# A grouped convolution over 4 phases by 32 channels, with the tile turned on VectorE instead of TensorE

### What does this kernel compute?

```python
# x (64, 32, 512); K = 9 taps, 4 groups of 8 channels; the sequence (32) is the channel axis
h = conv1d(x, weight, padding=4, groups=4) + (cond @ c_weight.T)[:, :, None] + bias[None, :, None]
q, k, v = (dequant_matmul(h, qw, scales) ...)      # 32 query heads, 8 key/value heads of 128
x = x + dequant_matmul(softmax(rope(q) @ rope(k).T / sqrt(128), causal) @ v, qw_o, scales_o)
x = x + ffn_with_lora(mix_by_experts(x, cond))     # small network on cond gives the mixing weights
```

### What does the change do?

The convolution's contraction now runs over 4 phases (position modulo 4) by 32 channels of x, and its output over 4 phases by 32 channels too: three shifts of a 128x128 matrix that the host prepares. x is loaded once instead of in four copies, and all 16 tiles have a place of their own. In the first eight tiles (ALONE) x and matrix are split in a high and a low part in float32r by ScalarE, GpSimd and VectorE, and three() makes three products of each shift. VectorE adds the bias and turns the tile in 32x32 blocks in SBUF. The order of the small network's parts between the tiles changes a little.

```diff
-FOLD = 4
-RAW = 4
+PHASES = 4
+ALONE = 8
+        convw_part = [wo[:, FOLDS * P * j:FOLDS * P * (j + 1)] for j in range(2)]
+        x_part = [[part[:, XW * s:XW * (s + 1)] for s in range(3)] for part in (ctx_hi, ctx_lo)]
+        h_turned = [acc[:, 7264:7776], acc[:, 0:512]]
+        LOADS = ((0, 1), (1, 4), (4, 8), (8, 12), (12, 16))
...
+            def raw_low(t):                                     # GpSimd
+                pool.wait_ge(raw_hi_ok, t + 1)
+                nc.gpsimd.tensor_tensor(x_part[1][t % 3], raw[t], f32(x_part[0][t % 3]), ALU.subtract).then_inc(raw_ok, 1)
+            for t in range(ALONE):
+                raw_low(t)
+                if t >= 5:
+                    take_qk(0, t - 5)
...
-            def bias_h(t, s):                                   # ScalarE
-                act.wait_ge(conv_done, t + 1)
-                act.wait_ge(cbias_ok, 4)
-                used(act, ht_done, t - 1)
-                nc.scalar.activation(h_tile[s], (q_bank[s] if t < 2 * RAW else s_bank)[:, :], ACT.Identity,
-                                     bias=cbias[:, bass.ds(t, 1)]).then_inc(h_ok, 1)
+            def raw_high(t):
+                loaded(act, t)
+                used(act, conv_done, t - 2)
+                nc.scalar.activation(x_part[0][t % 3], raw[t], ACT.Identity).then_inc(raw_hi_ok, 1)
+            act.wait_ge(convw_in, 16)
+            nc.scalar.activation(convw_part[0], convw, ACT.Identity).then_inc(convw_hi_ok, 1)
+            raw_high(0)
+            raw_high(1)
+            for t in range(ALONE):
+                if t + 2 < ALONE:
+                    raw_high(t + 2)
+                hT_high(t)
...
+            def bias_h(t):                                      # VectorE
+                dve.wait_ge(conv_done, t + 1)
+                dve.wait_ge(cbias_ok, 1)
+                used(dve, ht_done, t - 1)
+                nc.vector.tensor_tensor(h_tile[t % 2] ..., conv_bank(t) ..., cbias ... .to_broadcast([P, BPT, P]), ALU.add)
+            def turn_h(t):
+                dve.wait_ge(h_ok, t + 1)
+                used(dve, hT_ok, t - 1)
+                nc.vector.transpose(h_turned[t % 2], h_tile[t % 2]).then_inc(ht_done, 1)
+            between = {3: att_less_max, 4: att_rows, 5: ratios, 6: att_turned, 7: att_spread}
+            for t in range(ALONE):
+                bias_h(t)
+                if t:
+                    hT_low(t - 1)
+                turn_h(t)
+                if t in between:
+                    between[t]()
...
-                for k in range(FOLDS):                          # TensorE
-                    for b in range(BPT):
-                        first = b * XW + k * FOLD
-                        last = nc.tensor.matmul(dst[b * SEQ:(b + 1) * SEQ, :], convw[:, k * 32:(k + 1) * 32],
-                                                raw[r][:, first:first + HID], start=k == 0, stop=k == FOLDS - 1)
+                if t < ALONE:
+                    wide = [x_part[j][t % 3].rearrange("p (b x) -> p b x", b=BPT) for j in range(2)]
+                    last = three(dst, [([part[:, g * P:(g + 1) * P] for part in convw_part],
+                                        [part[:, :, g:g + P] for part in wide]) for g in range(FOLDS)])
+                else:
+                    window = raw[t].rearrange("p (b x) -> p b x", b=BPT)
+                    for g in range(FOLDS):
+                        last = nc.tensor.matmul(dst, convw[:, g * P:(g + 1) * P], window[:, :, g:g + P],
+                                                start=g == 0, stop=g == FOLDS - 1)
-            def turn_h(t, s):
-                pe.wait_ge(h_ok, t + 1)
-                    turn(q_bank[2 + s], h_tile[s]).then_inc(ht_done, 1)
```

More of the change, by code:

```diff
@@ L9 @@
+import itertools
 from contextlib import ExitStack
@@ L36 @@
 XW = HID + 2 * PAD
-FOLD = 4
-FOLDS = -(-TAPS // FOLD)
-RAW = 4
+PHASES = 4
+XP = XW // PHASES
+FOLDS = -(-(TAPS + PHASES - 1) // PHASES)
+ALONE = 8
 MIX = 8
@@ L79, in build @@
         wo_land = sb("wo_land", [P, BPT * XW])[:, :]
-        convw = sb("convw", [P, FOLDS * 32])[:, :]
+        convw = sb("convw", [P, FOLDS * P])[:, :]
         wo = sb("wo", [P, REP * HID], F32R)
@@ L89, in build @@
         mixw = sb("mixw", [P, TILES, SEQ])
-        cbias = sb("cbias", [P, TILES])
+        cbias = sb("cbias", [P, BATCH])
         mbias = sb("mbias", [P, TILES])
@@ L106, in build @@
         ident = con[:, IDN:IDN + 128]
-        h_tile = [acc[:, 7168 + 512 * s:7680 + 512 * s] for s in range(2)]
-        LAYERS, SPREADS = FOLDS * 8 + BATCH + 3 * P + 3 + 2 * MIX, P + MIX * BATCH
+        convw_part = [wo[:, FOLDS * P * j:FOLDS * P * (j + 1)] for j in range(2)]
+        x_part = [[part[:, XW * s:XW * (s + 1)] for s in range(3)] for part in (ctx_hi, ctx_lo)]
+        h_tile = [acc[:, 6240 + 512 * s:6752 + 512 * s] for s in range(2)]
+        h_turned = [acc[:, 7264:7776], acc[:, 0:512]]
+        LAYERS, SPREADS = BATCH + 3 * P + 3 + 2 * MIX, P + MIX * BATCH
         o = 1024
         su = {}
-        for name, rows, n in (("taps", P, FOLDS * 8), ("condT", P, BATCH), ("w0", P, 128), ("w1", P, 128),
+        for name, rows, n in (("condT", P, BATCH), ("w0", P, 128), ("w1", P, 128),
                               ("w2", P, MIX), ("cwT", P, 128), ("b0", P, 1), ("b1", P, 1), ("fb", P, 1),
@@ L121, in build @@
         layers, spreads = work[:, 1024:1024 + LAYERS], work[0:MIX, 1024 + LAYERS:1024 + LAYERS + SPREADS]
-        raw = [acc[:, r * BPT * XW:(r + 1) * BPT * XW] for r in range(RAW - 1)]
-        raw.append(wo_land)
+        raw = [acc[:, XW * t:XW * (t + 1)] if t < 12 else wo_land[:, XW * (t - 12):XW * (t - 11)]
+               for t in range(TILES)]
+        LOADS = ((0, 1), (1, 4), (4, 8), (8, 12), (12, 16))
         loraA = wo_land[:, 0:REP * HID]
@@ L153, in build @@
         con_in, set_in = sem("con_in"), sem("set_in")
-        x_in = [sem(f"x_in{r}") for r in range(RAW)]
+        x_in = [sem(f"x_in{g}") for g in range(len(LOADS))]
         su_pe, su_act, su_dve = sem("su_pe"), sem("su_act"), sem("su_dve")
-        cbias_ok, convw_ok = sem("cbias_ok"), sem("convw_ok")
+        cbias_ok, convw_in = sem("cbias_ok"), sem("convw_in")
         mix_ok = sem("mix_ok")
+        convw_hi_ok, convw_ok, raw_hi_ok, raw_ok = (sem(n) for n in ("convw_hi_ok", "convw_ok", "raw_hi_ok", "raw_ok"))
         conv_done, h_ok, ht_done, hT_hi_ok, hT_ok = (sem(n) for n in
@@ L212, in z_before, with conv_bank, loaded, of_tile @@
             return {6: 4, 7: 5}.get(i, i - 1)
-        def ktn(ap):
-            return ap.rearrange("p (k t n) -> p k t n", k=KT, t=1)
+        def conv_bank(t):
+            return q_bank[t % REP] if t < ALONE else (v_bank, s_bank)[t % 2]
+        def loaded(eng, t):
+            eng.wait_ge(x_in[[first <= t < end for first, end in LOADS].index(True)], 16)
+        def of_tile(part, t):
+            return part[:, :].rearrange("p (k t b o) -> p k t b o", k=KT, t=TILES, b=BPT)[:, :, t, :, :]
+        def turned_h(t):
+            return h_turned[t % 2].rearrange("p (b k o) -> p k b o", b=BPT, k=KT)
         def used(eng, signal, count):
@@ L245, in _, with load_x @@
             sp.dma_start(con[:, :], a["con"]).then_inc(con_in, 16)
[L247 to L255, removed]
+            def load_x(g):
+                first, end = LOADS[g]
+                to = acc[:, XW * first:XW * end] if end <= 12 else wo_land[:, 0:XW * (end - first)]
+                sp.dma_start(to, a["x_phases"][:, XW * first:XW * end]).then_inc(x_in[g], 16)
+            load_x(0)
+            load_x(1)
+            sp.wait_ge(x_in[0], 16)
+            sp.dma_start(scale[:, :, :].rearrange("p c k -> p (c k)"), a["scales"]).then_inc(scale_in, 16)
+            load_x(2)
+            sp.wait_ge(x_in[1], 16)
             def load(g, c):
@@ L262, in load_wo @@
                 sp.dma_start(wo_land[:, 0:REP * HID].bitcast(I32), a["wo"][g, :, :]).then_inc(wo_in, 16)
+            for c in range(CHUNKS):
+                load(0, c)
+            load_x(3)
+            load_x(4)
             sp.dma_start(wo_scale[:, :], a["wo_scale"]).then_inc(wo_scale_in, 16)
[L265 to L275, removed]
             def load_qk(g):
@@ L326, in _ @@
             load_wo(0)
+            sp.wait_ge(hT_ok, TILES)
             load_xT(0)
@@ L475, in body @@
                     sine_q(n + 1, h)
-            take_qk(0, *range(QK))
+            def raw_low(t):
[5 more added lines that the diff above has]
+                    take_qk(0, t - 5)
+            take_qk(0, 3, 4)
             take_wv(0)
@@ L557, in _ @@
         def _(act):
+            act.dma_start(convw, a["convw"]).then_inc(convw_in, 16)
             act.dma_start(layers, a["layers"]).then_inc(con_in, 16)
@@ L572, in exp_att, with hT_high @@
                 nc.scalar.activation(su["att"], su["att"], ACT.Exp).then_inc(su_act, 1)
-            def bias_h(t, s):
-                act.wait_ge(conv_done, t + 1)
-                act.wait_ge(cbias_ok, 4)
-                used(act, ht_done, t - 1)
```

(153 more changed lines are left out.)

### What does the profiler show before the change?

How to read it: one execution, slowest core, us unless ns; L and a number is a source line. 1 busy time by engine, 2 the same in 40 slices (tenths; PEclk the granted TensorE clock), 3 DMA queues, 4 the chain that set the end, 5 groups by cost and what they waited for, 6 DMA issues and landing times. The chain is left out here.

```text
span 877.6 us, 17925 instructions
## 1 busy us (share of the span) xinstructions
PE 859.6 (98%) x6758; PEld 667.3 (76%) x6758; DVE 665.3 (76%) x1022; ACT 657.9 (75%) x1098; POOL 589.1 (67%) x473
## 2 busy tenths in 40 slices
PE   9998899999999999999999999999999999899998
PEld 4355678888888888888888888888888888677776
DVE  2723888888888888888888888888888888877644
ACT  4476778888888888888898889888988898762341
POOL 1224877887788778877887688868886766661342
PEclk9999999999999999999999999999999999999999
DMA  9953532212121202121212121213121111421112
GB/s 372 363 169 120 163 117 75 80 37 68 27 83 33 74 23 84 35 72 24 86 37 72 26 85 37 74 25 85 37 73 25 26 25 25 161 86 49 60 50 72
DMA packets 30628, 70.94 MB, mean 81 GB/s; under 512 B 4248, under 2 KB 10152, under 8 KB 26960
## 3 DMA queue, kind: packets, MB, share of 16 engines
q1 hardware_dynamic: 30240, 69.41, 25.3%
q10 hardware_dynamic: 304, 0.40, 0.1%
HBM read 48.30 MB, written 4.20 MB: 60 GB/s over the span
## 5 line engine op out<-in xcount | busy, mean ns | idle before, releaser
L957 DVE SCALAR_TENSOR_TENSOR acc<-bank,wo_scale,acc 128x512 f32<-128x512 f32 x512 | 369.8, 739 | 65.5 <-PE bank L1255 63.3
L602 ACT ACTIVATE bank<-bank,scale 128x512 f32<-128x512 f32 x384 | 236.9, 660 | 40.7 <-PE bank L1212 32.8
L1211 PE MATMUL bank<-hT_hi,w 128*128 128x512 f32 x640 | 258.6, 404 | 1.6 <-DVE hT_lo L818 1.6
L1212 PE MATMUL bank<-hT_lo,w 128*128 128x512 f32 x640 | 250.1, 391 | 0.0
L1254 PE MATMUL bank<-ctx_hi,wo 128*128 128x512 f32 x496 | 195.3, 394 | 2.3 <-DVE acc L957 1.9
L1255 PE MATMUL bank<-ctx_lo,wo 128*128 128x512 f32 x496 | 193.9, 391 | 0.0
L425 POOL TENSOR_TENSOR work<-work,con 128x512 f32<-128x512 f32 x128 | 174.5, 1373 | 9.6 <-DVE work L910 2.5
L1211 PEld LDWEIGHTS bank<-hT_hi,w 128*128 128x128 f32 x640 | 120.1, 188 | 43.0 <-issue 6.6
L415 POOL TENSOR_TENSOR work<-work,con 128x512 f32<-128x512 f32 x90 | 116.2, 1291 | 50.1 <-ACT work L611 50.1
L1212 PEld LDWEIGHTS bank<-hT_lo,w 128*128 128x128 f32 x640 | 120.4, 188 | 21.6
L1254 PEld LDWEIGHTS bank<-ctx_hi,wo 128*128 128x128 f32 x496 | 93.1, 188 | 28.9 <-DVE acc L957 7.5
(11 more groups left out here) (147 smaller groups left out, 1248.2 us busy)
## 6 DMA issues: line engine op xcount, KB each, us to landing
acc<-in_x_taps SPq DMA_DIRECT2D x12, 1040.0 KB, 7.3
w<-in_qw SPq DMA_DIRECT2D x48, 256.0 KB, 3.9
work<-plain_k SPq DMA_DIRECT2D x64, 128.0 KB, 2.3
work<-work SPq DMA_DIRECT2D x64, 128.0 KB, 2.3
wo_land<-in_wo SPq DMA_DIRECT2D x8, 1024.0 KB, 5.1
wo_land<-in_x_taps SPq DMA_DIRECT2D x4, 1040.0 KB, 5.9
acc<-in_xT SPq DMA_DIRECT2D x4, 1024.0 KB, 7.2
out_x<-acc SPq DMA_DIRECT2D x7, 512.0 KB, 3.3
```

Of the source, the lines that this page charges most:

```text
L602: nc.scalar.activation(q_bank[h][:, :], q_bank[h][:, :], ACT.Copy, scale=scale_of(n // BLOCKS, C_Q + h, kt)).then_inc(q_scaled, 1)
L957: nc.vector.scalar_tensor_tensor(out=at, in0=(s_bank, v_bank)[k % 2][:, :], scalar=wo_scale[:, bass.ds(g * PARTS + KT * h + k, 1)], in1=at ...
L1211: nc.tensor.matmul(dst[:, :], at, hi, start=kt == 0, stop=False, skip_group_check=kt > 0)
L1212: return nc.tensor.matmul(dst[:, :], at, lo, start=False, stop=True, skip_group_check=kt > 0)
```

### How fast was the old version?

| | before |
|---|---|
| median of three runs | 879.47 us (879.37 to 879.64) |
| the profiled execution: its own time, its span | 879.62 us, 877.6 us |
| busy: PE, DVE, ACT, POOL | 859.6, 665.3, 657.9, 589.1 us |
| x in four shifted copies, 16 tiles | 1040.0 KB a tile |
| DVE busy in 10 to 20, 20 to 30, 30 to 40 us | 2.66, 4.54, 9.45 us |
| PE busy in 60 to 70, 70 to 80, 80 to 90, 90 to 100 us | 8.98, 9.52, 8.41, 7.61 us |
| share of the 16 DMA engines, 20 to 30 and 50 to 60 us | 1.02, 0.64 |
| granted clock of TensorE throughout | 1.00 |

### Faster or slower?

About level: a run takes 0.2% more time than it did.

The changed kernel takes 881.2 us (median of 20 runs, 880.33 to 882.8) against 879.59 us for the kernel before on the same chips: a ratio of 1.002, 95% interval 1.0014 to 1.0027. It is slower by 1.6 us where 6.5 us of gain were forecast.

What follows compares the result with a forecast made beforehand. VectorE was expected to bound the first stage in place of TensorE. First projection 3.2 us earlier, plus 5.3 us of turns removed, minus 2 us of waiting for sines, gives 6.5 us of gain: 873.0 us, range 869.0 to 877.5.

Steps and rivals of the forecast that it cites:

- the steady part from about 100 us on stays as it is: Attention steps from about 100 us to the end: claimed unchanged, so no term in the sum of 6.5 us.
- 2 us come back: First scores: they wait on the queries' four sines on GpSimd, behind VectorE turning a tile first; 2 us of gain lost.
- what was removed: Last eight tiles: TensorE no longer does the turns, 8 x 0.66 = 5.3 us of gain.
- full matmuls of 128 columns cost what the packed ones did: Last eight tiles: three full products of four passes should cost 2.79 us, like the packed ones.
- The first stage: Up to the first projection: VectorE sets the pace, 10.5 + 8 x 2.1 + 6.7, about 35 us, 3.2 us before 38.19.
- Bias, turn and low part: VectorE's added work for each tile: 0.69 + 0.71 + 0.69 = 2.1 us.
- 8.4 were forecast: Start of the first convolution: table load, two roundings and a subtraction come before it, near 8.4 us instead of 6.95.
- The way to slower that was named: First stage limited by the ring of three x parts: 3.3 us a tile, end at 883 us; chance of slower 0.09.

### Why was the prediction wrong?

**The main cause.** The kernel became slower instead of faster because the larger convolution matrix moved the tensors wo (the output weights) and ctx (what attention makes of the values) in SBUF, and with that the float32r matmuls of 512 columns in the attention steps became a little longer (median 392 to 396 ns instead of 389): a step took 22.251 us instead of 22.144, 3.1 us over 29 steps. It is shown in both directions. The kernel before with nothing but the two larger sizes took 882.88 us instead of 879.83; the changed kernel with all other tensors at their old places took 877.83 us, 2.0 us less than the kernel before. 128 bytes more ahead of wo were enough (882.75 us), 256 bytes (879.68 us) and 1024 bytes (879.93 us) cost nothing.

This is not the larger part of the miss. The forecast was 6.5 us of gain and the kernel lost 1.6 us. Of these 8.1 us, 4.9 were missing before the attention steps began, where TensorE was 1.65 us ahead instead of 6.5, and 3.1 were lost in the steps. So two steps of the forecast failed.

**The first step that failed: "the steady part from about 100 us on stays as it is."** The forecast took unchanged instructions for unchanged times. In the diff the line `convw = sb("convw", [P, FOLDS * P])` was read as a size and not as a shift of all that is allocated behind it: 1152 bytes, an odd multiple of 128. Some 660 of the kernel's 879 us are attention steps that TensorE fills, so 0.5% on a step outweighs a gain in the first 100 us. The Trainium skill, SBUF — State Buffer, section Operand start alignment, asks that an operand start at a multiple of its element size, as a condition for a legal access. All shifts tried here are multiples of the 4 bytes of an element, so the steps' 0.107 us is a matter of speed alone, and the runs decide it.

**The second step that failed: "2 us come back" on the wait for the sines.** This term of the sum measured 6.1 us. In the last eight tiles what was removed did go: full matmuls of 128 columns cost what the packed ones did (2.74 us against 2.79), and the lead grew from 3.4 us at the first projection to 7.7 us when TensorE came to the first scores, over six of the eight turns of 0.66 us. From there to the first full attention step it fell to 1.65 us:
- The wait for the sines of the queries was 4.94 us instead of 1.50, which took 3.4 us. The forecast saw them wait behind a VectorE that turns a tile first; after the change no sine waited for VectorE. They stand in GpSimd's queue behind its work on the first keys, which starts when ScalarE has taken these keys. TensorE was 5.7 us ahead when it made the last product of these keys, ScalarE handed them on only 4.8 us earlier, as it now had a tile's high part to make first, and in the time of that queue TensorE gained 2.0 us more. The queue itself took 12.61 us instead of 12.05.
- In that queue VectorE's cosines and GpSimd's work slowed each other: the four cosines had a median of 1.75 us and the sines of 1.70, where before three of the four cosines took 0.68 us and one, beside a sine, 1.78. The Trainium skill, SBUF — State Buffer, section SBUF: two separate sides, calls this the shared port pair: a VectorE instruction with both inputs in SBUF and a GpSimd one that reads SBUF exclude each other. By that rule, the trace agrees: 0.68 us for a cosine alone, 1.75 us for one beside GpSimd's work. It made the queue at most 0.6 us longer, so it is the smaller part of the wait.
- Behind that wait TensorE was granted half its clock (0.50, that is 1.2 GHz) for 64 small matmuls, which took 3.46 us instead of 1.77: another 1.7 us. A second dip, after a wait of 2.67 us, lay at 86.5 to 90 us; with it another 0.9 us went. The Trainium skill, TensorE: Matmul & The Clock Gate, section What's actually happening, says the same in general: the array's clock is gated by how busy it was, at one of two levels. The kernel before, whose longest wait in this stretch was 1.6 us, kept the full clock.

With the first scores moved behind the next convolution, the wait was 2.39 us and the kernel took 878.01 us, 3.2 us less than the changed kernel. With this and the old places it took 874.9 us, so the two causes are separate and add up, and with both mended the time lies 1.9 us above the forecast of 873.0 us. With either one alone the gain stayed at 1.8 to 2.0 us, less than a third of the 6.5 us.

**The first stage: right as a sum, with terms that cancel.** The forecast was a first projection at about 35 us, paced by VectorE; it came at 34.78 us instead of 38.19. Bias, turn and low part took 0.69, 0.71 and 0.68 us as taken, and VectorE was busy for 9.63 of the 10 us from 20 to 30 us. But the first product started at 7.09 us where 8.4 were forecast, and the stage behind it took 27.7 us instead of 26.6, so part of the hit is luck.

**The way to slower that was named was there, but small.** It was a first stage limited by the three places for the split x, ScalarE's rounding waiting behind the turned tile, at 3.3 us a tile, ending at 883 us. TensorE did wait for the split x five times, 4.7 us in all, and ScalarE ahead of it waited for VectorE's turned tiles; from 7.09 to 28.12 us the convolutions started 3.0 us apart in the mean. The stage still ended 3.4 us earlier, and the kernel became slower for other reasons.

### What carries over to other kernels?

A diff that changes the size of a tensor moves all tensors allocated behind it. Compare the duration of one untouched matmul and the length of one untouched step before and after; if they differ, pad the kernel before with the new sizes alone. Put new or enlarged buffers at the end, or round their size so that the tensors that TensorE reads move by a multiple of 256 bytes: here 256 and 1024 bytes cost nothing, 128 and 1152 did. And when TensorE's work in a stage shrinks, look for the wait whose chain starts on another engine, and ask how far ahead TensorE is where that chain starts: no more than that can be kept where it ends. Here the half clock was paid on top.

### What did the runs show of the hardware that was not expected?

- A shift of wo and ctx (and all behind them) by 128 bytes lengthens float32r matmuls of 512 columns in the attention steps from a median of 389 ns to 392 to 396, including those on tensors that did not move; shifts by 256 and 1024 bytes do not. The kernel took 882.75, 879.68 and 879.93 us against 879.7 to 879.8. A shift of 1152 bytes that leaves wo and ctx in place cost nothing (880.13 us). Why the place matters is not shown.
- The same cosine of 128x512 took 0.68 us on VectorE alone and 1.75 us beside a GpSimd instruction that reads SBUF.
- An idle stretch of 4.94 us of TensorE was followed by a granted clock of 0.50 for about 3 us. With idle stretches of 2.4 us at the same place one trace shows the dip and another does not. The changed kernel ranges over 2.5 us in 20 runs, with the lower mean clock in its slower runs (0.996 at 880.33 us, 0.990 at 882.8), the kernel before over 1.25.
